# A transformer layer on eight cores: the first tile's normalization is split between GpSimd and VectorE, and some loads are asked for in another order

## The edit

Units 0 and 1 are scaled by GpSimd, between its third and fourth pair of q/k weight loads, and no longer by VectorE. VectorE takes the statistics of units 0 to 3 in a row (these four have small buffers of their own, two of them in memory that the first up weights take later), scales units 2 and 3, and copies unit 3's transposes in ScalarE's place. It also copied, and copies, unit 7's. TensorE transposes units 2 and 3 one after the other, behind the first half group. ScalarE's Ln and Exp of unit 2 come before its copy of unit 1. The rows of units 8 and 9 are asked for when the first half of Wv has landed, and before bo (before: when the second half has, and after bo); Wo when the second half of Wv has landed (before: when the first v group was done); the first piece of the up weights also waits until the rows of unit 10 have landed.

```diff
+    def scaled(i):
+        return (gp_xn, i + 1) if i < 2 else (ve_xn, i - 1)
     def turned_copied(i):
-        return (free_x, ASIDE_TURNS.index(i) + 1) if i in ASIDE_TURNS else (free_t, turn_no[("x", i)] + 1)
+        if i in (3, 7):
+            return ve_turn, (3, 7).index(i) + 1
+        return (free_x, i) if i in ASIDE_TURNS else (free_t, turn_no[("x", i)] + 1)
 # TensorE
         for s, key in enumerate(block_keys(-1)[:HALVED[-1]]):
             q_or_k_half(key, 0)
-            if s < 2:
-                turn_x(2 + s)
+            if s == 0:
+                turn_x(2)
+                turn_x(3)
 # ScalarE
         ln_rstd(0)
         ln_rstd(1)
         turn_copy(0)
+        ln_rstd(2)
         turn_copy(1)
-        ln_rstd(2)
         ln_rstd(3)
         turn_copy(2)
-        turn_copy(3)
 # VectorE
-        ln_stats(0)
-        ln_stats(1)
-        ln_scale(0)
-        ln_scale(1)
-        ln_stats(2)
-        ln_stats(3)
+        for i in range(4):
+            ln_stats(i)
         ln_scale(2)
         ln_scale(3)
+        turn_copy(3)
 # GpSimd
-        for h in range(6):
+        def ln_scale(i):
+            E.wait_ge(ac_rstd, i + 1)
+            E.tensor_scalar(xn[i][:], xr[i][:], mv[i][:, 0:1], rstd[i][:, 0:1],
+                            ALU.subtract, ALU.mult).then_inc(gp_xn, 1)
+        for h in range(3):
+            qk_load(h)
+        ln_scale(0)
+        ln_scale(1)
+        for h in range(3, 6):
             qk_load(h)
...
-        E.wait_ge(*filled(("v", 0, 0, 0)))
+        E.wait_ge(ld_wv[1], 16)
         w_pieces(wo_sb, wo_h, ld_wo)
         E.wait_ge(*filled(("q", 1, 4)))
+        E.wait_ge(*ln_source(10)[1])
         w1_load(0)
 # SyncE
-        E.wait_ge(ld_wv[1], 16)
-        E.dma_start(out=bo_sb[:], in_=bass.AP(bo_h.tensor, 0, [[0, 128], [1, 1024]])).then_inc(ld_bo, 16)
+        E.wait_ge(ld_wv[0], 16)
         xl_load(8)
         xl_load(9)
+        E.dma_start(out=bo_sb[:], in_=bass.AP(bo_h.tensor, 0, [[0, 128], [1, 1024]])).then_inc(ld_bo, 16)
```

More of the change, by code:

```diff
@@ L253, in build_nc @@
     eps_sb = at("eps_sb", SMALL + 384, 1, F32)
[L254 to L257, removed]
+    small_at = [SMALL + 416, SMALL + 480, W1A, W1A + 64]
+    stat = [at(f"stat_{i}", a, 12, F32) for i, a in enumerate(small_at)]
+    small_at = [SMALL + 544, SMALL + 576, W1A + 128, W1A + 160]
+    mv = [at(f"mv_{i}", a, 2, F32) for i, a in enumerate(small_at)]
+    small_at = [SMALL + 608, SMALL + 640, W1A + 192, W1A + 224]
+    lnv = [at(f"lnv_{i}", a, 1, F32) for i, a in enumerate(small_at)]
+    small_at = [SMALL + 672, SMALL + 704, W1A + 256, W1A + 288]
+    rstd = [at(f"rstd_{i}", a, 1, F32) for i, a in enumerate(small_at)]
     nmax = at("nmax", SMALL + 736, 8, F32)
@@ L304, in build_nc @@
     ve_c = sem("ve_c")
+    gp_xn, ve_turn = sem("gp_xn"), sem("ve_turn")
     gp_id, ve_zero, pe_warm = sem("gp_id"), sem("ve_zero"), sem("pe_warm")
@@ L362, in ln_source, with small @@
         return xl[i % 2], (ld_xl[i % 2], 64 * ((i - 8) // 2 + 1))
+    def small(i):
+        return i if i < 4 else i % 2
+    def scaled(i):
+        return (gp_xn, i + 1) if i < 2 else (ve_xn, i - 1)
     def turned(i):
@@ L397, in turn_x @@
         def turn_x(i):
-            E.wait_ge(ve_xn, i + 1)
+            E.wait_ge(*scaled(i))
             if i == 0:
@@ L624, in ln_rstd @@
             E.wait_ge(ve_var, i + 1)
-            E.activation(lnv[i % 2][:], mv[i % 2][:, 1:2], ACT.Ln,
+            E.activation(lnv[small(i)][:], mv[small(i)][:, 1:2], ACT.Ln,
                          bias=eps_sb[:, 0:1]).then_inc(ac_ln, 1)
             E.wait_ge(ac_ln, i + 1)
-            E.activation(rstd[i % 2][:], lnv[i % 2][:], ACT.Exp, scale=-0.5).then_inc(ac_rstd, 1)
+            E.activation(rstd[small(i)][:], lnv[small(i)][:], ACT.Exp, scale=-0.5).then_inc(ac_rstd, 1)
         def turn_copy(i):
@@ L729, in ln_stats @@
             E.wait_ge(*loaded)
-            chained(E.bn_stats(stat[i % 2][:, 0:6], src[:, 0:512]))
-            n = chained(E.bn_stats(stat[i % 2][:, 6:12], src[:, 512:1024]))
+            chained(E.bn_stats(stat[small(i)][:, 0:6], src[:, 0:512]))
+            n = chained(E.bn_stats(stat[small(i)][:, 6:12], src[:, 512:1024]))
             E.wait_ge(ve_c, n)
-            E.bn_aggr(mv[i % 2][:], stat[i % 2][:]).then_inc(ve_var, 1)
+            E.bn_aggr(mv[small(i)][:], stat[small(i)][:]).then_inc(ve_var, 1)
         def ln_scale(i):
@@ L741, in ln_scale @@
                 E.wait_ge(ve_blk, i - 2 - BY_DMA + 1)
-            E.tensor_scalar(xn[i % 2][:], src[:], mv[i % 2][:, 0:1], rstd[i % 2][:, 0:1],
+            E.tensor_scalar(xn[i % 2][:], src[:], mv[small(i)][:, 0:1], rstd[small(i)][:, 0:1],
                             ALU.subtract, ALU.mult).then_inc(ve_xn, 1)
@@ L1039, in xl_load @@
             if i >= 10:
-                E.wait_ge(ve_xn, i - 1)
+                E.wait_ge(*scaled(i - 2))
             src = (x_h if n < 4 else x2_h)[n % 4 * 512:(n % 4 + 1) * 512, :]
```

## The computation

```python
def attn(src):                     # 8 heads of 128, blocks of 64 tokens
    q = (src @ Wq + bq).reshape(B, nb, 64, 8, 128)   # k, v alike
    probs = softmax(einsum('bnqhd,bnkhd->bhnqk', q, k) * 128 ** -0.5)
    return einsum('bhnqk,bnkhd->bnqhd', probs, v).reshape(B, S, D) @ Wo + bo
def ffn(x):                        # then 5 spiking steps on y, averaged
    y = square(relu(x @ W_fc.T)) @ W_proj.T
    return spikes(y) / 5
x = x + attn(layernorm(x))
x = x + ffn(layernorm(x))
```

## Baseline

| | |
|---|---|
| time, median of 3 runs | 706.18 us (705.73 to 706.35) |
| the profiled execution's own time | 705.53 us |
| its span, slowest core (core 3) | 704.0 us |
| spans of cores 0 to 7 | 703.3, 701.4, 702.1, 704.0, 703.3, 701.3, 703.7, 701.9 us |
| TensorE busy | 690.7 us, 98% of the span |
| VectorE, ScalarE, GpSimd busy | 56%, 25%, 7% |
| share of the chain that ended last | TensorE 91%, VectorE 5%, DMA 2% |
| mean granted TensorE clock | 0.998 to 1.000 of full speed on all cores |

### Its profile

The page is one execution under the profiler, slowest core; times in us unless marked ns, Lnnn a source line. Parts: engine busy times, 40 slices in busy tenths (PEclk is TensorE's granted clock), DMA queues, the critical chain, the costliest instruction groups (busy, mean ns, idle before and its releaser), DMA issues.

```text
span 704.0 us, 10753 instructions; the slowest of 8 cores (701.3 to 704.0 us)
## 1 busy us (share of the span) xinstructions
PE 690.7 (98%) x3828; PEld 328.9 (47%) x3828; DVE 392.7 (56%) x597; ACT 177.0 (25%) x328; POOL 52.5 (7%) x100
## 2 busy tenths in 40 slices
PE   7999999999999999999999999999999999999996
PEld 3565444444444444444444444444444444444455
DVE  5057764776687588347655227845225865221477
ACT  3444540550351135130003331002331001332000
POOL 3312110211015000000000000000000000000000
PEclk9999999999999999999999999999999999999999
DMA  8997986598659995496351002262002142100011
GB/s 183 188 204 134 150 159 205 99 231 195 164 177 205 240 213 100 138 165 182 119 180 60 1 1 61 67 203 90 1 1 61 38 142 82 39 1 1 31 45 46
DMA packets 31156, 80.94 MB, mean 115 GB/s; under 512 B 5632, under 2 KB 6144, under 8 KB 30336
## 3 DMA queue, kind: packets, MB, share of 16 engines
q0 software_dynamic: 13536, 33.56, 26.9%
q1 hardware_dynamic: 15264, 38.30, 18.6%
q10 hardware_dynamic: 2304, 8.39, 3.0%
HBM read 82.33 MB, written 16.78 MB: 141 GB/s over the span
## 4 chain that ended last, share of the span: by engine, by line
PE 91%; DVE 5%; DMA 2%; issue 1%; ACT 1%; SPq 0%; DVEq 0%; ACTq 0%
PE ps_m L477 31%; PE ps_y L557 30%; PE ps_m L422 11%; PE ps_m L464 8%; PE ps_m L450 6%; DMA xl<-x 1%; PE ps_m L439 1%; PE ps_m L557 1%; DMA xr<-x 1%; DVE pt_sb L796 1%; PE ps_y L504 1%; PE ps_y L539 0%; DVE stat L730 0%; DVE stat L731 0%; DVE pt_sb L792 0%
## 5 line engine op out<-in xcount | busy, mean ns | idle before, releaser
L477 PE MATMUL ps_m<-xn2t,w_sb 128*128 128x512 bf16 x1024 | 222.3, 379 | 0.1
L557 PE MATMUL ps_y<-w_sb,h_sb 128*128 128x512 bf16 (+1 forms) x1024 | 214.8, 372 | 0.0
L477 PEld LDWEIGHTS ps_m<-xn2t,w_sb 128*128 128x128 bf16 x1024 | 99.9, 98 | 120.2
L557 PEld LDWEIGHTS ps_y<-w_sb,h_sb 128*128 128x128 bf16 x1024 | 100.2, 98 | 114.2
L652 ACT ACTIVATE h_sb<-ps_m 128x512 bf16<-128x512 f32 x128 | 76.3, 597 | 263.4 <-PE ps_m L477 263.4
L827 DVE TENSOR_TENSOR h_sb<-h_sb 128x512 bf16<-128x512 bf16 x128 | 52.9, 424 | 121.3 <-ACT h_sb L652 121.2
L837 DVE SCALAR_TENSOR_TENSOR acc_sb<-ps_y,acc_sb 128x1024 bf16<-128x1024 f32 (+2 forms) x72 | 77.5, 1077 | 7.5
L450 PE MATMUL ps_m<-wv_sb,xnt 128*128 128x512 bf16 x256 | 56.7, 379 | 1.1 <-ACT q_sb L642 1.1
L464 PE MATMUL ps_m<-wo_sb,attn_sb 128*128 128x512 bf16 x256 | 55.9, 379 | 0.0
L422 PE MATMUL ps_m<-xnt,wk_sb 128*128 128x512 bf16 x232 | 54.8, 379 | 0.0
L422 PE MATMUL ps_m<-xnt,wq_sb 128*128 128x512 bf16 x224 | 53.0, 379 | 0.0
(11 more groups left out here) (72 smaller groups left out, 392.5 us busy)
## 6 DMA issues: line engine op xcount, KB each, us to landing
xr<-x SPq DMA_DIRECT2D x32, 512.0 KB, 7.1
xl<-x SPq DMA_DIRECT2D x96, 128.0 KB, 4.6
w_sb<-Wfc POOLq DMA_DIRECT2D x32, 256.0 KB, 9.6
x<-xr ACTq DMA_DIRECT2D x16, 512.0 KB, 5.4
out<-xr POOLq DMA_DIRECT2D x12, 512.0 KB, 3.0
w_sb<-Wpr POOLq DMA_DIRECT2D x16, 256.0 KB, 31.8
xn2t<-blk SPq DMA_DIRECT2D x64, 64.0 KB, 2.0
w_sb<-Wpr POOLq DMA_DIRECT2D x4, 1024.0 KB, 15.4
```

Source lines behind the costliest of these rows:

```text
L477: m = E.matmul(bank(key)[:], w1_sb[fc // 4][:, k0:k0 + 128], tokens(xn2t, c, 0, 4), start=(c == 0), stop=(c == 7))
L557: return E.matmul(out, h_sb[fc][:, tt * 128:(tt + 1) * 128], w2_sb[fc // 4][:, k0:k0 + n], start=(fc == 0), stop=(fc == 31))
```

## A guess before measuring

TensorE, working 98% of the span, was taken to bound the kernel; 706.18 less 1.1 (third tile) and 0.6 (start) gave about 704.5. Predicted: 704.6 us, 8 in 10 between 703.0 and 707.0.

## On the chip

The kernel needs nearly the same time, 0.49% more.

| | before | changed kernel |
|---|---|---|
| time, median of 6 runs | 706.04 us | 709.70 us |
| ratio to before, 95% interval | 1 | 1.0049 (1.0033 to 1.0064) |
| the profiled execution's own time | 705.53 us | 709.53 us |
| spans of cores 0 to 7 | 701.3 to 704.0 us | 706.9, 707.4, 707.2, 707.3, 707.3, 708.0, 707.2, 706.4 us |
| GpSimd busy | 52.5 us | 59.2 us |

What follows compares the result with a forecast made beforehand.

Steps and rivals of the forecast that it cites:

- TensorE bounds the kernel: Whole kernel: TensorE works 98% of the span, so a change gains only where TensorE stands still, rare from 22 us on.
- the start: Scaling of units 0 and 1 up to the second projection halves: earlier halves gain 2.29 - g, taken as 0.6 us.
- the third tile: Unit 10's rows land 5.31 us after VectorE is free; sooner rows save TensorE's 1.12 us bank wait on the slowest cores.
- g: GpSimd's time to scale one unit at the start, bounded between 0.82 and 4.3 us, taken as 1.7.
- The formula built on it: At the start: first half moves to about 13.07 + g, second halves to 16.57 + g, a gain of 2.29 - g.
- the 0.6: Gain in us forecast at the start with g at 1.7, some liable to be lost at the second tile's scaled rows.
- The strongest way to the other side: At the start, g near 4.3: unit 1 scaled at 16.9, second halves 3.9 later, kernel 709.0 us; slower given 0.15.
- The new order of statistics, transposes and copies: At the start: second halves follow the first three halves and two transposes directly, about 3.5 us after the first half starts.

## Review

### Why the kernel got slower, and where the prediction failed

The prediction was 704.6 us (703.0 to 707.0), faster; measured were 709.5, slower.

The main cause of the outcome is GpSimd's time for scaling a unit: 3.8 us where VectorE takes 0.81. With units 0 and 1 scaled by VectorE again, and the orders of transposes, copies and the third tile's loads as changed, the kernel took 704.53 us. The loss of 5.0 us against that has two parts. About 3.2 are the late rows themselves: the change with fillers (matmuls whose results are not used) that keep TensorE at work while it waits took 707.68. The other 1.9 (2.5 by the ratios) are TensorE's clock: on core 3 TensorE stood 3.13 and then 3.03 us, its granted clock fell from 1.00 to 0.50, and the transposes, fillers and first half behind that ran slow.

The traces give the same parts, read where the first q/k group of all 512 tokens starts, as a mean of the eight cores of one execution each:

| kernel | cores, us | mean, us |
|---|---|---|
| before | 20.35 to 21.64 | 21.0 |
| before, with the loads' new order | 20.67 to 22.07 | 21.4 |
| changed, VectorE scales units 0 and 1 | 20.67 to 21.85 | 21.1 |
| changed, with fillers in the waits | 24.11 to 24.26 | 24.1 |
| changed | 25.32 to 26.87 | 26.0 |

The scaling on GpSimd is 3.0, the clock 1.9, and the orders of transposes and copies nothing that stands out: the first two kernels start alike, and their means differ by 0.3. On every core the shift of this group, less the wait for a bank that it had before, gives the growth of its span within 0.4 us; on core 3 it is 4.52 less 1.12, or 3.4, and the span grew by 3.3.

Point by point:

- *TensorE bounds the kernel, and only the start and the third tile matter.* Right, by the sum for each core above. But the start was read on core 3, where the first half waited for unit 1's rows; on the other seven it waited last for Wq, 0.57 to 1.66 us, so earlier rows alone would not have moved it there.
- *The third tile's rows, asked for without the weights in their way, save 1.1 us on the slowest cores.* Right. The kernel before with only the loads' new order took 705.13 instead of 706.52, and the 1.12 us in which TensorE waited for a bank were gone. With the old order of the loads in the changed kernel the wait was 1.13 again. That other cores lost nothing there was read from core 1 alone: it holds for 1, 2, 5 and 7, while 0, 4 and 6 lost 0.5 to 0.9.
- *GpSimd scales a unit in about 1.7 us (g), so the start gains 0.6.* This is the step that failed. The only GpSimd row of the same kind, 0.54 us for 128 columns, gave 4.3 for 1024 when scaled up, VectorE's row gave 0.82, and a value near the lower one was taken with nothing measured behind it. The truth, 3.8, lay near the upper. The Trainium skill, "GPSIMD Engine Reference", Engine selection, calls GpSimd's one-input work roughly line rate; this trace disagrees, with 3.8 us for 1024 columns, some 3.7 ns a column, and the measurement decides. The formula built on it (first half at 13.07 + g) also let unit 1 start on GpSimd at 10.75, when its statistics are ready; with g above about 2.4 GpSimd is still at unit 0, which it begins at 8.2 and here left at about 12.0, so g counts twice. Whether the 0.6 would have come with g at 1.7 stays open: no run had such a scaling.
- *The strongest way to the other side: g near 4.3, 709.0 us.* This is what happened, with 709.5. It held the right mechanism and the late scaled rows at nearly their size, and it took the second halves 3.9 later; core 3 shows 4.5. It left the clock out, 1.9 us, and its g was 0.5 too large, which counts twice and hid half of that; so its closeness is in part luck.
- *The new order of statistics, transposes and copies brings the second halves closer to the first.* It does: on core 3 the distance was 4.9 us before, 4.0 in the changed kernel and 3.7 with the fillers (forecast 3.5). A gain in time from it is hinted at and not shown. With VectorE scaling, core 3 had two groups waiting for their weights (0.39 and 0.21 us) and the first half waiting 1.19 for ScalarE's copy. That kernel took 704.53, the kernel before with only the loads' new order 705.13, and eight of its ten runs lie below the lowest of the other's. That hints at a gain of 0.6, but the intervals of the two ratios overlap, and the means of 21.1 and 21.4 in the table differ no more than those of two kernels with the same start.

What stays open: whether GpSimd's 3.8 us would be shorter with VectorE idle. That was not tried. The two scalings of a core run beside different work of VectorE and differ by 1% (3.81 and 3.85 on core 3), which speaks against it.

### What to carry to other kernels

Before work is moved to an engine that is idle, take that engine's own rate from a row of that engine and scale it by the columns; one row of 0.54 us for 128 columns gave 4.3 for 1024 here, against 3.8 measured, and the bound from the other engine gave 0.82. If the engine that bounds the kernel will stand while it waits, count the wait and then what a lower clock takes afterwards: here 1.9 us on 3.2. A change in several parts is worth splitting: the order of the loads was a gain of 1.4 us that the scaling on GpSimd hid.

### What the hardware showed that was not expected

- GpSimd's scaling of 128x1024 from float32 to bf16 with two per-partition operands took 3.77 to 3.85 us on the eight cores, 4.7 times VectorE's 0.81.
- VectorE's scaling of unit 2, begun at 14.72 while GpSimd scaled unit 1 (until 15.82), took 1.66 us and ended 0.56 after GpSimd; on the eight cores it began between 14.71 and 15.33 and ended 0.55 or 0.56 after GpSimd each time. Unit 3's, with no scaling on GpSimd, took 0.81. VectorE's statistics beside GpSimd kept their 0.67 to 0.69. The Trainium skill, "SBUF — State Buffer", Who interferes with whom, says that VectorE's tensor_scalar in its two-port mode and GpSimd block each other for a whole instruction; the trace agrees for the scaling; no row shows the mode. Here it cost nothing, as unit 3's deviation came later anyway (18.57).
